# Adjacency kernel on eight cores: new places for the stores, for the steps of the edge slots, and for one of the result's stores

## What was changed

The 16 stores of `acc` no longer follow VectorE block by block: they wait until the rows of x for the slots have been gathered (`s_edgex`), behind the first eight stores of `yT`. The gather of the slots' degrees goes ahead of the gather of the slots' rows of `acc`. On TensorE `prefix`, `fill`, `pair_rows`, `transpose_edges`, `project` and `score_rows` stand two quarters to four quarters of a tile earlier in most cases, and `row_sums` moves from the final product into tile 15; `corrections` moves from block 12 to block 8 of the first final product. VectorE picks the valid pairs right behind tile 6, ahead of its part of the weights, and ScalarE and VectorE take the two parts of the weights later and in other places. `old_rows` moves behind tile 14 and `slot_factors` ahead of tile 15. The last quarter of the result is stored by SyncE's queue.

```diff
@@ -318,22 +318,30 @@
             sp.wait_ge(s_ownlo, NB)
             for k, w in enumerate((wkT, wqT)):
                 sp.dma_start(w_in[:, k], w.rearrange("(k p) d -> p k d", p=P)).then_inc(s_w, 16)
-            for b in range(NB):
-                sp.wait_ge(s_sum, b + 1)
-                sp.dma_start(acc_rows[b], acc[:, b]).then_inc(s_accst, 16)
+            sp.wait_ge(s_sum, NB)
             for k, b in enumerate((bk, bq)):
                 sp.dma_start(bias[:, k], b.partition_broadcast(P)).then_inc(s_bias, 16)
             sp.wait_ge(s_degrows, 1)
             sp.dma_start(deg_tab.rearrange("(b p) o -> b (p o)", p=P), deg_rows).then_inc(s_degst, 16)
-            for k in range(NB):
+            def store_y(k):
                 sp.wait_ge(s_ylo, k + 1)
                 sp.dma_start(y_rows[k], yT[:, k].rearrange("p a i -> p (a i)")).then_inc(s_yst, 16)
+
+            for k in range(8):
+                store_y(k)
+            sp.wait_ge(s_edgex, 32)
+            for b in range(NB):
+                sp.dma_start(acc_rows[b], acc[:, b]).then_inc(s_accst, 16)
+            for k in range(8, NB):
+                store_y(k)
             sp.wait_ge(s_norm3_act, 1)
             sp.dma_start(out_rows[0][:, 0:D // 2], res3[:, 0, 0:D // 2]).then_inc(s_out, 16)
             sp.wait_ge(s_norm3_act, 2)
             sp.dma_start(out_rows[0][:, D // 2:D], res3[:, 0, D // 2:D]).then_inc(s_out, 16)
             sp.wait_ge(s_norm3, 1)
             sp.dma_start(out_rows[1][:, D // 2:D], res3[:, 1, D // 2:D]).then_inc(s_out, 16)
+            sp.wait_ge(s_norm3_act, 3)
+            sp.dma_start(out_rows[1][:, 0:D // 2], res3[:, 1, 0:D // 2]).then_inc(s_out, 16)
             sp.wait_ge(s_out, 2 * 16 * OB)
 
         @block.gpsimd
@@ -378,12 +386,12 @@
             for k, at in ((0, objI), (1, subI)):
                 pool.indirect_dma_start(edge_x[:, k], None, x,
                                         bass.IndirectOffsetOnAxis(ap=at, axis=0)).then_inc(s_edgex, 16)
+            pool.wait_ge(s_degst, 16)
+            pool.indirect_dma_start(deg_e, None, deg_tab,
+                                    bass.IndirectOffsetOnAxis(ap=subI, axis=0)).then_inc(s_dege, 16)
             pool.wait_ge(s_accst, 16 * NB)
             pool.indirect_dma_start(u0_slot, None, acc_tab,
                                     bass.IndirectOffsetOnAxis(ap=subI, axis=0)).then_inc(s_accslot, 16)
-            pool.wait_ge(s_degst, 16)
-            pool.indirect_dma_start(deg_e, None, deg_tab,
-                                    bass.IndirectOffsetOnAxis(ap=subI, axis=0)).then_inc(s_dege, 16)
             pool.wait_ge(s_yst, 16 * NB)
             pool.indirect_dma_start(y_slot.rearrange("p a i -> p (a i)"), None, y_tab,
                                     bass.IndirectOffsetOnAxis(ap=subI, axis=0)).then_inc(s_yslot, 16)
@@ -576,18 +584,20 @@
                 times_m(k, q * QUARTER, (q + 1) * QUARTER)
                 if (k, q) == (6, 2):
                     turn_degrees()
+                elif (k, q) == (9, 1):
+                    prefix()
                 elif (k, q) == (10, 1):
-                    prefix()
-                elif (k, q) == (11, 1):
                     fill()
-                elif (k, q) == (11, 3):
+                elif (k, q) == (10, 3):
                     pair_rows()
+                elif (k, q) == (12, 0):
+                    transpose_edges()
                 elif (k, q) == (13, 0):
-                    transpose_edges()
-                elif (k, q) == (13, 3):
                     project()
-                elif (k, q) == (14, 3):
+                elif (k, q) == (14, 1):
                     score_rows()
+                elif (k, q) == (15, 2):
+                    row_sums()
 
             def product(m, blocks, cols, bank):
 
@@ -609,11 +619,9 @@
 
             parts = ((0, slice(0, D)), (1, slice(0, D // 2)), (1, slice(D // 2, D)))
             pe.wait_ge(s_ylo, NB - 3)
-            product(0, range(0, 4), parts[0][1], 0)
-            row_sums()
-            product(0, range(4, 12), parts[0][1], 0)
+            product(0, range(0, 8), parts[0][1], 0)
             corrections()
-            product(0, range(12, NB), parts[0][1], 0)
+            product(0, range(8, NB), parts[0][1], 0)
             product(1, range(NB), parts[1][1], 1)
             changed_rows(0, parts[0][1], 0)
             changed_rows(1, parts[1][1], 1)
@@ -740,12 +748,11 @@
             roots(3)
             own_rows(3)
 
-            def high_w():
+            def high_w(w):
                 act.wait_ge(s_w, 32)
                 act.wait_ge(s_sum, NB)
-                for w in range(2):
-                    for k in range(KB):
-                        A.activation(wT[:, w, k, 0], w_in[:, w, k], ACT.Copy, scale=WS).then_inc(s_whi, 1)
+                for k in range(KB):
+                    A.activation(wT[:, w, k, 0], w_in[:, w, k], ACT.Copy, scale=WS).then_inc(s_whi, 1)
 
             def high_y(k):
                 act.wait_ge(s_yscale, k // 4 + 1)
@@ -792,25 +799,37 @@
             for b in range(4):
                 high_v(b)
             high_y(5)
-            high_w()
             high_y(6)
+            high_w(0)
+            high_y(7)
+            high_w(1)
             high_v(4)
             high_v(5)
-            high_y(7)
-            for k in range(8, 13):
-                high_v(2 * k - 10)
-                high_v(2 * k - 9)
-                high_y(k)
+            high_y(8)
+            high_v(6)
+            high_v(7)
+            high_y(9)
+            high_v(8)
+            high_v(9)
+            high_y(10)
             act.wait_ge(s_count, 1)
             edges_found = act.value_load(count[0:1, 0:1], min_val=0, max_val=E + OVER * EP)
+            high_v(10)
+            high_v(11)
+            high_y(11)
             high_edges()
-            act.wait_ge(s_var0, 1)
-            A.activation(dev_s[:, 1:2], mean_var_s[:, 1, 1:2], ACT.Sqrt, scale=XS ** -2, bias=eps_slot).then_inc(s_dev0, 1)
+            high_v(12)
+            high_v(13)
+            high_y(12)
+            high_v(14)
+            high_v(15)
             A.activation(early[:, 0:1], ones16[:, 0:1], ACT.Exp)
             high_y(13)
             exponentials()
             A.activation(early[:, 1:2], ones16[:, 0:1], ACT.Sqrt)
             high_y(14)
+            act.wait_ge(s_var0, 1)
+            A.activation(dev_s[:, 1:2], mean_var_s[:, 1, 1:2], ACT.Sqrt, scale=XS ** -2, bias=eps_slot).then_inc(s_dev0, 1)
             high_y(15)
             act.wait_ge(s_vars, 1)
             A.activation(dev_s[:, 0:1], mean_var_s[:, 0, 1:2], ACT.Sqrt, scale=XS ** -2, bias=eps).then_inc(s_devs, 1)
@@ -859,8 +878,6 @@
                 normalise(m, 0)
                 if m == 0:
                     normalise(m, 1)
-            act.wait_ge(s_norm3_act, 3)
-            act.dma_start(out_rows[1][:, 0:D // 2], res3[:, 1, 0:D // 2]).then_inc(s_out, 16)
 
         @block.vector
         def _(dve):
@@ -1209,29 +1226,26 @@
             low_y(5)
             dve.wait_ge(s_degT, 1)
             V.tensor_copy(deg_rows, ps[0:NB, PREFIX_BANK, P:2 * P]).then_inc(s_degrows, 1)
-            low_w(0)
             low_y(6)
+            pick_valid()
             low_y(7)
-            low_w(1)
-            pick_valid()
-            low_y(8)
             low_v(4)
             slot_hots()
-            low_y(9)
+            low_y(8)
+            slot_indices()
             low_v(5)
-            slot_indices()
-            low_y(10)
             compare_pairs()
             dve.wait_ge(s_count, 1)
             edges_found = dve.value_load(count[0:1, 0:1], min_val=0, max_val=E + OVER * EP)
-            low_v(6)
+            low_y(9)
+            low_w(0)
+            low_y(10)
+            low_w(1)
             low_y(11)
-            low_v(7)
+            low_edges()
+            for b in range(6, 10):
+                low_v(b)
             low_y(12)
-            low_edges()
-            low_v(8)
-            old_rows()
-            low_v(9)
             low_v(10)
             attention_scores()
             low_y(13)
@@ -1239,11 +1253,12 @@
             maxima()
             edge_values()
             low_y(14)
+            old_rows()
             low_v(12)
+            slot_factors()
             low_y(15)
             for b in range(13, NB):
                 low_v(b)
-            slot_factors()
             row_scales()
             slot_rows()
             row_changes()
```

## The computation

```python
# x: 2048 x 512, adj: 2048 x 2048 of zeros and ones with a unit diagonal
def _L0_gnn_ref(inst_feature, aggregator_matrix, rel_pair_index, Wq, bq, Wk, bk):
    q = (inst_feature[sub] @ Wq.T + bq).reshape(-1, HEADS, DK)
    k = (inst_feature[obj] @ Wk.T + bk).reshape(-1, HEADS, DK)
    att = ((q * k).sum(-1) / np.sqrt(DK)).T
    scores = jnp.zeros((HEADS, n, n)).at[:, sub, obj].set(att)
    scores = jnp.where(mask[None], -jnp.inf, scores)      # mask: no edge in adj
    scores = scores.at[:, di, di].set(1e-07)
    return (jax.nn.softmax(scores, axis=2).sum(axis=0) / HEADS) @ inst_feature

def _L1_gnn_ref(x, Coefficient2, A):                      # both of the last two are adj
    adj = adjacent_mat((A + A.T) * 0.5)                   # plus identity, scaled by roots of degrees
    return (Coefficient2 @ adj) @ x

x = _layernorm(x + _L0_gnn_ref(x, adj, pairs, Wq, bq, Wk, bk))
x = _layernorm(x + _L1_gnn_ref(x, adj, adj))
```

## Baseline

| what | us or share |
|---|---|
| time, median of 3 (lowest, highest) | 227.34 (224.93, 255.63) |
| the profiled execution: its own time | 226.19 |
| its span, slowest core (core 3) | 224.5 |
| spans of cores 0 to 7 | 218.6, 224.3, 216.1, 224.5, 221.3, 219.0, 219.4, 215.5 |
| granted TensorE clock of cores 0 to 7 | 0.994, 0.971, 0.992, 0.976, 0.985, 0.994, 0.991, 0.995 |
| TensorE busy with matmuls | 210.8 (94%) |
| VectorE, ScalarE, GpSimd busy | 135.6, 108.3, 113.1 |
| chain that ended last, by engine | PE 86%, DMA 5%, SPq 3%, issue 2%, ACT 1% |
| chain, by line | L433 45%, L527 27%, L599 9%, DMA of adjT 5% |

### Profiler output for the unedited kernel

How to read it: one execution, slowest core, us unless ns; L and a number is a source line. 1 busy time by engine, 2 the same in 40 slices (tenths; PEclk the granted TensorE clock), 3 DMA queues, 4 the chain that set the end, 5 groups by cost and what they waited for, 6 DMA issues and landing times.

```text
span 224.5 us, 3631 instructions; the slowest of 8 cores (215.5 to 224.5 us)
## 1 busy us (share of the span) xinstructions
PE 210.8 (94%) x1308; PEld 125.4 (56%) x1308; DVE 135.6 (60%) x383; ACT 108.3 (48%) x220; POOL 113.1 (50%) x103
## 2 busy tenths in 40 slices
PE   7799999999999999999999946999999999999980
PEld 5344444444445544444445822888889857645760
DVE  1521222221495687799999996256678688698511
ACT  2355457482067575708507698498563341400021
POOL 6488888888882488888888885220001500010000
PEclk9999999999999999999999995899999999999996
DMA  5999999999999999999998989994500600020011
GB/s 108 275 269 304 262 291 270 312 306 322 334 324 319 343 321 348 325 331 335 335 317 278 298 236 343 336 250 105 187 25 26 181 32 0 23 71 5 4 50 50
DMA packets 20922, 49.68 MB, mean 221 GB/s; under 512 B 4533, under 2 KB 7234, under 8 KB 19234
## 3 DMA queue, kind: packets, MB, share of 16 engines
q1 hardware_dynamic: 17600, 48.12, 67.0%
q0 software_dynamic: 2880, 1.05, 4.4%
q10 hardware_dynamic: 418, 0.21, 0.3%
HBM read 42.46 MB, written 6.82 MB: 220 GB/s over the span
## 4 chain that ended last, share of the span: by engine, by line
PE 86%; DMA 5%; SPq 3%; issue 2%; ACT 1%; DVE 0%
PE ps L433 45%; PE ps L527 27%; PE ps L599 9%; DMA arena<-adjT 5%; PE ps L488 2%; SPq L276 2%; PE ps L446 1%; ACT arena L692 1%; PE ps L500 1%; SPq L287 0%; SPq L286 0%; PE ps L607 0%; SPq L282 0%; PE ps L477 0%; ACT arena L852 0%
## 5 line engine op out<-in xcount | busy, mean ns | idle before, releaser
L374 POOL DMA_INDIRECT arena<-adj,arena x80 | 104.9, 1311 | 37.0 <-issue 33.8
L433 PE MATMUL ps<-arena 128*128 128x512 f16 x496 | 108.6, 379 | 0.2 <-ACT arena L692 0.2
L433 PEld LDWEIGHTS ps<-arena 128*128 128x128 fp8e4 x496 | 48.0, 98 | 58.0 <-ACT arena L692 1.2
L527 PE MATMUL ps<-arena 128*128 128x256 f16 x512 | 61.6, 278 | 4.7 <-issue 4.7
L527 PEld LDWEIGHTS ps<-arena 128*128 128x128 fp8e4 x512 | 50.2, 99 | 15.5 <-issue 7.9
L692 ACT ACTIVATE arena<-arena 128x1024 fp8e4<-128x1024 f32 x30 | 31.7, 1057 | 34.6 <-DMA arena<-adjT 25.1
L1079 DVE SCALAR_TENSOR_TENSOR arena<-arena 128x1024 fp8e4<-128x1024 f32 x26 | 31.0, 1225 | 9.1 <-issue 5.2
L885 DVE SCALAR_TENSOR_TENSOR arena<-arena 128x512 f16<-128x512 f32 x16 | 11.1, 692 | 30.2 <-issue 17.6
L599 PE MATMUL ps<-arena 128*128 128x256 f16 (+1 forms) x144 | 21.5, 308 | 0.0
L599 PEld LDWEIGHTS ps<-arena 128*128 128x128 f16 x144 | 13.9, 98 | 6.6
L753 ACT ACTIVATE arena<-ps,arena 128x256 f16<-128x256 f32 x16 | 7.3, 469 | 16.9 <-PE ps L527 9.5
(11 more groups left out here) (203 smaller groups left out, 145.2 us busy)
## 6 DMA issues: line engine op xcount, KB each, us to landing
arena<-adjT SPq DMA_DIRECT2D x30, 512.0 KB
arena<-adj SPq DMA_DIRECT2D x13, 1024.0 KB
arena<-x SPq DMA_DIRECT2D x16, 256.0 KB
arena<-x SPq DMA_DIRECT2D x4, 1024.0 KB
acc_tab<-arena SPq DMA_DIRECT2D x16, 256.0 KB
y_tab<-arena SPq DMA_DIRECT2D x16, 128.0 KB
arena<-adj,arena POOLq DMA_INDIRECT x80
arena<-adjT SPq DMA_DIRECT2D x4, 256.0 KB, 6.8
```

The costliest lines, as they stand in the source:

```text
L374: pool.indirect_dma_start(valid[:, c:c + 1], None, adj_flat, bass.IndirectOffsetOnAxis(ap=idx[:, c:c + 1], axis=0)).then_inc(s_valid, 16)
L433: r = nc.tensor.matmul(ps[:, n % 4 if n >= 8 else n, :], adjT8[:, j, n * P:(n + 1) * P], xhl[:, j, part], start=(j == part == 0), stop=(j ...
L527: r = nc.tensor.matmul(ps[:, y_bank(k), 0:OWN], sym8[:, j, k * P:(k + 1) * P], own[:, j, part], start=(j == part == 0), stop=(j == NB - 1 ...
```

## A guess before measuring

From 128 us on TensorE was taken to set the time, nearly without a gap; 227.3 - 2.0 (last store) - 3.2 (stall) - 1.0 (pair steps) = 221.1 us. Predicted 221.0 us, range 216.5 to 226.5.

## Measured

Run time went up by 1.4%.

| | before | changed |
|---|---|---|
| median, us | 227.32 (8 runs) | 230.81 (8 runs) |
| lowest, us | 224.93 | 228.77 |
| ratio, with 95% interval | | 1.0135 [1.0072, 1.0199] |
| profiled execution: time; span of the slowest core | 226.19; 224.5 (core 3) | 231.74; 230.0 (core 5) |

The changed kernel is slower by 1.35%, where 2.8% less was forecast. Both medians contain executions in which some cores ran much longer (up to 271.51 us), and the ratio leaves them out. 227.3 us times 0.0135 is 3.1 us (interval 1.6 to 4.5 us).

A forecast was written before the change was run, and what follows sets the result against it.

The forecast's parts named there:

- The last store by SyncE's queue takes 2.0 us off: Kernel's end: last result quarter lands in 1.8 us on SyncE's queue, 4.0 on ScalarE's; about 2.0 us off every core.
- The held stores free the late cores of their stall, 3.2 us: TensorE, 128 to 140 us, cores 1 and 3: holding `acc` stores removes or shrinks the stall; core 4 ends 3.2 us earlier.
- The prediction's other suspect: Stall on cores 1 and 3: comes from remaining loads of x and weights, so they keep it; part of the 227 us case.
- Flags and slots made sooner give back about 1 us: Core 4, 155 to 195 us, loses 4.3 us waiting for pair steps; earlier flags, slots and less DMA traffic return about 1 us.
- strongest way to the other side: Stall stays on cores 1 and 3; earlier pair steps make TensorE wait for VectorE, cancelling the tail's gain: 227 us; no separate chance.

The follow-up runs named there:

- the stores put back: Changed kernel with the 16 stores of `acc` back in their old place, each behind its own sum; 228.95 us, ratio 1.0182 to the kernel before.
- three steps later: Changed kernel with TensorE's transposes two quarters later, projection and row scores one quarter each; 231.84 us, ratio 1.0154 to the kernel before.
- the changed kernel's second turn: Changed kernel run once more, unchanged, on the second chip; 227.64 us, ratio 1.0000 to the kernel before.
- without the waits: Changed kernel with `low_w(0)` behind tile 7, transposes two quarters later and projection one; 225.78 us, ratio 0.9882 to the kernel before.

## Looking back

### Why the prediction was wrong

**The main cause.** The change makes TensorE wait about 1.6 us on the cores that set the time, where it waited for nothing before. This is what the runs show of the slowdown; it is about half of the 3.1 us that the first comparison measured, and the rest is open. The change lets VectorE pick the valid pairs before it makes the low parts of the two weights (the second of the two f16 numbers into which each weight is split, 2.49 us a weight). So both weights now stand between the slots' indices and the rows that the projection of the slots needs. VectorE has those rows 0.9 us sooner than before, but TensorE comes to the projection 2.5 us sooner. On the slowest core of the changed kernel TensorE stood 1.36 us ahead of the transposes and 0.24 us ahead of the projection, and the stretch from the last diagonal product to the last matmul took 75.96 us, against 74.32 us on the slowest core before. With one weight's low part moved into an idle time of VectorE, the transposes two quarters later and the projection one, that stretch fell to 74.20 us on the latest core and the ratio to the kernel before to 0.988 [0.982, 0.995], where the changed kernel measured 1.000 [0.995, 1.005] on the same chip.

**"The last store by SyncE's queue takes 2.0 us off": mis-sized, no more than 0.2 us.** The 1.8 us was the median landing of three stores, two of them issued with nothing else to do, and the 4.0 us that of the last. After the change the last of four takes 3.6 us, though its queue is SyncE's, and the third takes 2.0 us. So the long landing goes with the place of the last store rather than with the queue. The last matmul to the end took 6.40 us (mean of 8 cores) before and 6.21 after; with that store alone moved, 6.23; and 6.20 (mean of 7 cores) in a kernel that held the stores of `acc` and left the last store on ScalarE's queue. The Trainium skill, "DMA: Bandwidth & Descriptors", section "Queues, rings and completion order", says that SyncE's and ScalarE's queues have their rings on the same 16 DMA engines; by that rule a change of queue gains little, and the trace agrees.

**"The held stores free the late cores of their stall, 3.2 us": wrong.** The stall is a time of many short gaps of TensorE between 129 and 141 us. On the slowest core before, its first gap opened at 129.15 us, 0.1 us ahead of the first store of `acc` (129.27 us), so the trace before already spoke against the stores. With the stores held, the slowest core had a worse stall: TensorE busy 4.28 of 12 us between 128 and 140 us, after 7.30 before. With held stores alone on the kernel before a core was busy 8.37 of 12 us, with no DMA issued by SyncE from 129.05 to 137.58 us. That other cores issued the same stores without a stall was in the prediction as an aside and should have decided. The prediction's other suspect, the loads of x and the weights that remain, is not excluded: SyncE issues the loads of the weights at 127.7 to 128.7 us on the slowest core of either kernel, just ahead of the gaps, and no run moved them.

**"Flags and slots made sooner give back about 1 us": wrong on the cores that count, and it turned the sign.** The pair steps are the small steps of the edge slots. The 4.3 us that core 4 lost between 155 and 195 us did shrink, to 1.5 us, more than the 1 us forecast. But all cores now lose about 1.6 us, the late ones too, which had lost none. Being late had hidden their pair steps' chain. The prediction named this as its strongest way to the other side (227 us), and put too small a price on it since it did not lay VectorE's new order against its rows: 2 x 2.49 us of weights, 3 x 0.4 us of `low_y` and 0.9 us to the first rows of the projection.

**The sum.** The forecast was 6.2 us less, and the ratio says 3.1 us more, 9.3 us apart. The store at the end accounts for 1.8 us of that, the stall for 3.2 us, and the pair steps for 2.6 us (1.6 us lost in place of 1.0 us won); 1.7 us stay open.

**What stays open.** The traces give the change +1.6 us and at most -0.2 us, which is 0.6% of 227 us. The first comparison measured 1.35% [0.72, 1.99], the second 0.00% [-0.47, 0.46], and neither interval holds 0.6%. The rest differs between them and sits ahead of the last diagonal product, where the order on TensorE is the same in both kernels: from the last matmul of the first product to there the stalled cores took 21.1 and 21.4 us before, 25.1 after, and 19.6 and 20.0 us when the changed kernel ran again on the second chip. One trace of each does not tell whether the change has a part in that. One more thing points at the cores rather than at the change, without proving it. In the four other executions behind the 1.35%, core 7 ended last (226.9 to 228.1 us), where it was core 1 or 3 in the trace before. In the one trace of the changed kernel core 7 finished the first product at 129.56 us, 5 to 8 us behind the other seven, after gaps of 3.08 and 1.80 us that have no releaser, in a stage that the change leaves as it was. What causes these gaps and the stall was not found.

### What to carry to other kernels

Read the waits on the cores that end last, not on those that show most idle time: a late core hides waits that an early core pays for, so a chain sped up for early cores can cost the end if it gets longer in one link. When work is moved ahead of other work on an in-order engine, add up by rows what now stands between the producer and its consumer. A landing time taken from stores issued in the middle says little of the last one.

### What the runs showed of the hardware

- TensorE of some cores falls into gaps that have no releaser, at intervals of about 0.76 or 1.5 us, at a DMA share of 0.86 to 1.0. They were seen between 129 and 141 us in all eight traces: cores 1 and 3 of the kernel before, core 5 of the changed one, core 3 with the stores put back, core 3 with the held stores alone, core 1 with the last store alone, cores 1 and 3 with three steps later and in the changed kernel's second turn, and core 1 without the waits. They cost such a core 5.6 to 12.6 us, and on all of them but the one with the held stores alone the granted clock fell to 0.5 (1.2 of 2.4 GHz) for 3.4 to 10.2 us. A few other cores lost 0.9 to 2.8 us in the same way, and most had nothing of it in the same program. The Trainium skill, "TensorE: Matmul & The Clock Gate", Part 1, describes a clock that is let go by activity and falls when idle; the trace agrees, and the gaps came first (from 129 us, the clock fell at 134 to 135 us on core 5 after and core 3 before).
- On cores 0 and 1 of the changed kernel the granted clock was 0.81 from about 178 us on, for 45.2 and 43.6 us, here on core 0:

```profile
195.00:210.00 15.00, 15.00 (x79) 8.30 (x77) 9.03 (x20) 0.29 (x1) 0.94 (x1) 0.81 0.08 21
```

  It made the stretch 82.9 us long there in place of 76.0. Cores 2 and 3 of the same die stayed at 1.00. The Trainium skill, "TensorE: Matmul & The Clock Gate", Part 1, tells of a limiter that takes a whole die to 13/16 of the clock; the value agrees with the row, but two of the die's four cores were not touched. These two cores were not the slowest.
